# Attention to feed-forward transition: first query quarter projected and normalised inside attention, without the second barrier

## The edit

- Memory homes are given by address (`at`); the attention output `O` is four tiles `Oq`, `h2q` two quarters in turn instead of all four, and `xb`, `xsq`, `rstd`, `nmr` are one per quarter. The eight PSUM banks of the last phase are named `bank`.
- The barrier between attention and projection is gone; semaphores take its place.
- The eight projection tiles of quarter 0 run inside attention blocks 29 and 30 (of 0 to 31), their residuals, copies and squares on VectorE there, their moments as 16 matmuls in block 31, and the normalising of halves 0 and 1 on VectorE in block 31. ScalarE makes the reciprocal deviation between two exponentials of block 31.
- The weight quantiser's steps (`YB`) are dealt out anew: 11 for 10 in most blocks, 8 for 7 in each fourth, none in the last two.
- The remaining 24 tiles have four PSUM banks in turn instead of two, the moments of a quarter are made in one go, and the quantiser's pieces 0 and 1 and the normalising of halves 2 and 3 are spread over the tiles from `jj` = 11 on.
- Halves 4 and 5 are normalised in up 1, halves 6 and 7 in up 2; each piece waits only for its own half.

```diff
-    YB = ([(1, 1, 1, 2, 2, 2, 1) if b % NQS < NQS - 1 else (1, 1, 1, 1, 1, 1, 1) for b in range(NB - NQS)]
-          + [(1, 2, 1, 2, 2, 2, 2)] * NQS)
+    YB = ([(1, 2, 1, 2, 2, 2, 1) if b % NQS < NQS - 1 else (1, 1, 1, 1, 1, 1, 2) for b in range(NB - NQS)]
+          + [(1, 2, 1, 2, 2, 2, 2), (1, 1, 1, 1, 1, 1, 2), (0,) * 7, (0,) * 7])
...
+    OUT_MM = {NB - 3: (0,) * 13 + (5, 5, 6), NB - 2: (3,) * 16}
...
# plan()
-                if pieces[i][0] == "x" and not all(("n", k) in ends for k in ((pieces[i][1],) if pieces[i][1] < 2 else range(4, 8))):
+                if pieces[i][0] == "x" and ("n", pieces[i][1]) not in ends:
...
-                if queue and not (pending and len(pending) > 1):
+                if queue and len(pending) < (1 if queue[0][0] == "n" else 2):
...
-        for jj in range(KC * NQS):
+        push_x(0)
+        push_x(1)
+        for k in (2, 3):
+            queue.append(("n", k))
+        for jj in range(KC, KC * NQS):
             slot = ("p", jj)
             count[slot] = 0
-            if jj in (12, 14, 20, 22):
-                queue.append(("n", (12, 14, 20, 22).index(jj)))
-                finish(slot)
-            if jj == 23:
-                push_x(0)
-                push_x(1)
-            if jj >= 23:
-                for _ in range(2):
-                    step(slot)
+            if jj >= KC + 3:
+                step(slot)
...
-                if q == 0:
-                    queue.extend(("n", k) for k in range(4, 8))
                 if q < 3:
+                    if q:
+                        queue.extend(("n", k) for k in (2 * q + 2, 2 * q + 3))
                     push_x(2 * q + 2)
...
# ScalarE, in attention
+                if b == NB - 1 and kt == 17:
+                    for i in range(2):
+                        e.wait_ge(d_pws[i], 16 * (NWP // 2))
+                    square_of_mean(0)
+                if b == NB - 1 and kt == 21:
+                    rstd_of(0)
-        barrier(e, 2)
...
# ScalarE, behind attention
-        for jj in range(KC * NQS):
+        modulate(0)
+        modulate(1)
+        for jj in range(KC, KC * NQS):
             qs, oc = divmod(jj, KC)
-            moments(jj)
-            if qs >= 1 and oc == 2:
+            copies(jj)
+            if qs >= 2 and oc == 4:
+                square_of_mean(qs - 1)
+            if qs >= 2 and oc == 5:
                 rstd_of(qs - 1)
             after(("p", jj))
+        square_of_mean(NQS - 1)
         rstd_of(NQS - 1)
...
# VectorE, in attention
+            if b == NB - 2:
+                for jj in (1, 2):
+                    residual(jj)
+                    copies(jj)
+                for _ in side:
+                    pass
+            if b == NB - 1:
+                residual(7)
+                copies(7)
...
+            elif b < NB - 2:
+                if b == NB - 3:
+                    add_bias(0)
...
+                if b == NB - 3:
+                    residual(0)
+                    copies(0)
+            elif b == NB - 2:
+                for jj in (3, 4):
+                    residual(jj)
+                    copies(jj)
+                scale_block(b - 1)
+                residual(5)
+                copies(5)
+                add_bias(1)
+                residual(6)
+                copies(6)
+            else:
+                scale_block(b - 1)
+                variance2(0)
+                mean_rstd2(0)
+                for k in range(2):
+                    for _ in normalise(k):
+                        pass
         evict_block(NB - 1)
-        barrier(e, 2)
...
+        def copies(jj):
+            xs = x_own[:, jj, 0:QS]
+            e.drain()
+            e.tensor_copy(xb[0][:, jj, :], xs)
+            e.tensor_tensor(xsq[0][:, jj, :], xs, xs, ALU.mult).then_inc(s_xb, 1)
...
# TensorE, in attention
+                if b in OUT_MM:
+                    k = sum(OUT_MM[b][:j]) + (sum(OUT_MM[NB - 3]) if b == NB - 2 else 0)
...
+                    while k < end:
+                        hi = min(end, KC * (k // KC + 1))
+                        out_project(k // KC, k % KC, k % KC + hi - k)
+                        k = hi
+                if b == NB - 1 and 3 <= j < 7:
+                    moments(0, 2 * (j - 3), 2 * (j - 2))
...
# TensorE, behind attention
-        barrier(e, 2)
...
-        for jj in range(KC * NQS):
-            out_project(jj)
-            if jj >= 2:
-                moments(jj - 2)
-        moments(KC * NQS - 2)
-        moments(KC * NQS - 1)
+        for jj in range(KC, KC * NQS):
+            out_project(jj, 0, KC)
+            if jj % KC == 2 and jj > 2 * KC:
+                moments(jj // KC - 1, 0, KC)
+        moments(NQS - 1, 0, KC)
```

More of the change, by code:

```diff
@@ L135, in build, with at @@
     scr2 = kb[1][:].bitcast(F32).rearrange("p (r k) -> p r k", r=2)
-    with contextlib.ExitStack() as m3:
[L137 to L148, removed]
+    def at(kb_at, name, shape, dt):
+        with contextlib.ExitStack() as m:
+            if kb_at:
+                sb(f"under_{name}", [P, 256 * kb_at], F32, m)
+            return sb(name, shape, dt, m)
@@ new lines, in build @@
+    Oq = [at(lo, f"O{i}", [P, KC, QS], BF16) for i, lo in enumerate((1, 25, 9, 17))]
+    vb = [at(33 + 8 * i, f"vb{i}", [P, KT, P], BF16) for i in range(2)]
+    pbuf = [at(49 + 2 * i, f"pb{i}", [P, 1024], BF16) for i in range(NPB)]
+    so = [at(61 + 2 * i, f"so{i}", [P, QS], F32) for i in range(2)]
+    ss = at(65, "ss", [P, QS], F32)
+    rb = [at(67 + 2 * i, f"rb{i}", [P, QS], F32) for i in range(2)]
+    wtile = [at(71 + 8 * i, f"wtile{i}", [P, QN], F32) for i in range(2)]
+    wqp = at(87, "wqp", [P, QN], F32)
@@ new lines, in build @@
+    wqs = [at(95 + 2 * i, f"wqs{i}", [P, 512], F32) for i in range(2)]
+    wout = [at(99 + 4 * i, f"wout{i}", [P, QN], BF16) for i in range(2)]
+    hq = [at(lo, f"hq{i}", [P, FIC, QS], BF16) for i, lo in enumerate((41, 1))]
+    h2q = [at(lo, f"h2q{i}", [P, KC, QS], BF16) for i, lo in enumerate((33, 63))]
+    qt = [at(71 + 8 * i, f"qt{i}", [P, QN], F32) for i in range(2)]
+    qa = [at(87 + 4 * i, f"qa{i}", [P, QN], BF16) for i in range(3)]
+    qs_ = [at(103 + 2 * i, f"qs{i}", [P, 512], F32) for i in range(2)]
@@ L149, in build @@
+    xb = [at(lo, f"xb{i}", [P, KC, QS], BF16) for i, lo in enumerate((33, 41, 1, 41))]
+    xsq = [at(lo, f"xsq{i}", [P, KC, QS], BF16) for i, lo in enumerate((79, 49, 63, 49))]
+    rstd = [at(lo, f"rstd{i}", [P, QS], F32) for i, lo in enumerate((99, 25, 29, 99))]
+    nmr = [at(lo, f"nmr{i}", [P, QS], F32) for i, lo in enumerate((101, 27, 31, 101))]
+    silu_sb = sq
+    with contextlib.ExitStack() as m3:
         s_ps = [psum(f"s_ps{i}", P, 1024, m3) for i in range(2)]
@@ L152, in build @@
     with contextlib.ExitStack() as m6:
[L153 to L172, removed]
+        bank = [psum(f"bank{i}", P, QS, m6) for i in range(8)]
+    ring = [bank[i] for i in (6, 7, 0, 1, 2, 3, 4, 5)]
     WP = ([(src[:, :, 256 * j:256 * (j + 1)], 8, 256, wq_dr[2 * j + u])
@@ L221, in build @@
     d_pw, d_pws = sems("d_pw", 2), sems("d_pws", 2)
-    s_pq, s_pwq, d_xr = sem("s_pq"), sem("s_pwq"), sem("d_xr")
+    s_pq, s_pwq, d_xr = sem("s_pq"), sem("s_pwq"), sems("d_xr", 2)
     d_wpj, s_pj, s_pjev = sem("d_wpj"), sem("s_pj"), sem("s_pjev")
@@ L261, in plan @@
         size = {"n": 2, "f": 4, "b": 3}
+        ends[("n", 0)] = ends[("n", 1)] = None
         def push_x(k):
@@ L356, in build, with place_x @@
     PIECES, ORDER, COUNT, BESIDE = plan()
+    MODS = {item[1]: 2 + sum(o[0] == "n" for o in ORDER[:j]) for j, item in enumerate(ORDER) if item[0] == "f"}
     NTH = [sum(p[0] == PIECES[i][0] for p in PIECES[:i]) for i in range(len(PIECES))]
+    moment_ps = [(bank[6], bank[7]), (bank[4], bank[5])]
+    def place_x(k):
+        return h2q[k // 2 % 2][:, :, 256 * (k % 2):256 * (k % 2 + 1)]
     def place(i):
         kind, k, n, w, c0, m = PIECES[i]
-        return h2q[:, :, w * k:w * (k + 1)] if kind == "x" else hq[k % 2][:, c0:c0 + n, w * m:w * (m + 1)]
+        return h2q[k // 2 % 2][:, :, w * (k % 2):w * (k % 2 + 1)] if kind == "x" else hq[k % 2][:, c0:c0 + n, w * m:w * (m + 1)]
     def banks():
@@ L452, in prog_sync @@
                 for s in range(2 * (b - NB + 4), 2 * (b - NB + 5)):
-                    e.dma_start(x_own[:, :, SL * s:SL * (s + 1)], x_in[s]).then_inc(d_xr, 16)
+                    e.dma_start(x_own[:, :, SL * s:SL * (s + 1)], x_in[s]).then_inc(d_xr[s // 2], 16)
             for i in range(NWP):
@@ L460, in prog_sync @@
             e.wait_ge(d_pws[i], 16 * (NWP // 2))
-        e.wait_ge(d_xr, 16 * NQS)
-        barrier(e, 2)
         gather_sums(NB - 1)
+        e.wait_ge(s_S, KT * NB)
         def load_gu(n):
@@ L495, in prog_sync @@
         e.wait_ge(d_out, 16 * 4 * KC)
-        barrier(e, 3)
+        barrier(e, 2)
     def prog_gpsimd(e):
@@ L644, in prog_scalar, with square_of_mean, rstd_of @@
         barrier(e, 1)
+        def square_of_mean(qs):
+            e.wait_ge(s_st, qs + 1)
+            if qs == 3:
```

(176 more changed lines are left out.)

## What the kernel has to compute

```python
# x: (4, 4096, 1024); 16 heads of 64; feed-forward width 2816
mod = (silu(c) @ wmod).reshape(4, 6, 1, 1024)
sa, ca, ga, sb, cb, gb = (mod[:, i] for i in range(6))
ga = sign(ga) * max(abs(ga), 0.25); gb = sign(gb) * max(abs(gb), 0.25)
h = layernorm(x) * (1 + ca) + sa
x = x + ga * (softmax_attention(h @ w_qkv) @ w_proj + b_proj)
h = layernorm(x) * (1 + cb) + sb                 # LN2
# fp4(): blocks of 16 along the last dim, scaled by max/6, rounded to the E2M1 grid
u = silu(fp4(h) @ fp4(w_gate).T) * (fp4(h) @ fp4(w_up).T)
x = x + gb * (fp4(u) @ fp4(w_down).T)
```

## The kernel as it stood

| | before |
|---|---|
| median of 3 runs | 2073.29 us (2068.78 to 2165.58) |
| the profiled execution's own time | 2072.65 us |
| its span (slowest core, core 1) | 2071.1 us |
| spans of the eight cores | 2063.1 to 2071.1 us |
| busy TensorE / VectorE / ScalarE | 1781.1 / 1582.0 / 1416.8 us |
| granted TensorE clock, median of either die | 0.955, 0.956 |

### One profiled run, no edit

The page is one execution under the profiler, slowest core; times in us unless marked ns, Lnnn a source line. Parts: engine busy times, 40 slices in busy tenths (PEclk is TensorE's granted clock), DMA queues, the critical chain, the costliest instruction groups (busy, mean ns, idle before and its releaser), DMA issues.

```text
span 2071.1 us, 31653 instructions; the slowest of 8 cores (2063.1 to 2071.1 us)
## 1 busy us (share of the span) xinstructions
PE 1781.1 (86%) x10416; PEld 627.0 (30%) x10416; DVE 1582.0 (76%) x1713; ACT 1416.8 (68%) x1504; POOL 64.8 (3%) x103
## 2 busy tenths in 40 slices
PE   1499999999999999999999977885877895796878
PEld 0144333222222332323322222231332332332333
DVE  2788588777777776868778688757798999995891
ACT  2666499999999999999999998765632322321310
POOL 0000000000000000000000000000000000000001
PEclk8699999999999999999999999997998998998998
DMA  9455554222223222233122274100433342343333
GB/s 256 146 133 133 144 177 164 73 73 72 69 67 83 88 71 70 73 78 93 39 92 73 69 179 142 57 6 21 129 115 102 102 148 92 116 141 114 102 122 132
DMA packets 99388, 215.10 MB, mean 104 GB/s; under 512 B 51872, under 2 KB 52128, under 8 KB 94112
## 3 DMA queue, kind: packets, MB, share of 16 engines
q1 hardware_dynamic: 82352, 140.73, 22.4%
q0 software_dynamic: 16304, 68.16, 11.7%
q10 hardware_dynamic: 576, 4.19, 0.7%
HBM read 186.98 MB, written 34.47 MB: 107 GB/s over the span
## 4 chain that ended last, share of the span: by engine, by line
PE 53%; DVE 19%; DVEq 13%; ACT 6%; DMA 4%; issue 4%; ACTq 1%; SPq 0%; POOLq 0%
PE s_ps L1279 13%; PE pv_ps L1299 11%; PE aux L1209 11%; PE sm_ps L1312 7%; PE v_ps L1194 5%; ACT pb L656 4%; DVEq L1118 4%; DVEq L1087 3%; DVE qt L1117 3%; DVE qt L1120 2%; DMA wm<-wmod 2%; DVE qa L1102 2%; PE pj_ps L1363 2%; DVEq L1103 2%; DVE qa L1086 1%
## 5 line engine op out<-in xcount | busy, mean ns | idle before, releaser
L656 ACT ACTIVATE pb<-s_ps,negc 128x1024 bf16<-128x1024 f32 x1024 | 1049.6, 1125 | 33.8 <-PE s_ps L1281 24.3
L1279 PE MATMUL s_ps<-qb,kb 64*128 64x512 bf16 x1024 | 394.5, 385 | 39.7 <-ACT pb L656 29.5
L1281 PE MATMUL s_ps<-qb,kb 64*128 64x512 bf16 x1024 | 398.0, 389 | 0.0
L1299 PE MATMUL pv_ps<-pb,vb 128*64 128x512 bf16 x2048 | 321.7, 394 | 14.3 <-DVE so L960 13.6
L1209 PE MATMUL aux<-h,wqk 128*128 128x512 bf16 x768 | 282.4, 389 | 0.0
L695 ACT ACTIVATE qa<-qt 128x2048 bf16<-128x2048 f32 (+1 forms) x32 | 57.7, 1803 | 219.3 <-DVE qt L1105 219.3
L1312 PE MATMUL sm_ps<-pb,ones 128*32 128x512 bf16 x2048 | 205.5, 391 | 0.0
L1406 PE MATMUL dn_ps<-h2q,wgu 128*128 128x512 bf16 x704 | 162.5, 387 | 36.6 <-DVE hq L1136 21.3
L1279 PEld LDWEIGHTS s_ps<-qb,kb 64*128 64x128 bf16 x1024 | 94.8, 93 | 308.4 <-issue 306.7
L1209 PEld LDWEIGHTS aux<-h,wqk 128*128 128x128 bf16 x768 | 72.5, 96 | 206.1 <-issue 194.7
L745 DVE TENSOR_REDUCE wqs<-wtile 128x256 f32<-128x2048 f32 (+2 forms) x34 | 120.5, 3544 | 6.2 <-DMA wq_dr<-wout 4.8
(11 more groups left out here) (142 smaller groups left out, 2326.0 us busy)
## 6 DMA issues: line engine op xcount, KB each, us to landing
wgu<-wq_dr SPq DMA_DIRECT2D x44, 1024.0 KB, 5.0
wd<-wq_dr SPq DMA_DIRECT2D x41, 512.0 KB, 4.1
xs<-x SPq DMA_DIRECT2D x8, 2048.0 KB, 11.9
wtile<-wmod POOLq DMA_DIRECT2D x16, 1024.0 KB, 6.3
wq_dr<-wout SPq DMA_DIRECT2D x32, 512.0 KB, 3.5
wtile<-wgate POOLq DMA_DIRECT2D x11, 1024.0 KB, 8.5
wtile<-wup POOLq DMA_DIRECT2D x11, 1024.0 KB, 8.5
wtile<-wdown POOLq DMA_DIRECT2D x10, 1024.0 KB, 8.7
```

What stands on the lines that cost most here:

```text
L656: e.activation(pbuf[G % NPB][:], s_ps[G % 2][:], AF.Exp, bias=negc[pp % 2][:], scale=0.125).then_inc(s_E, 1)
L1279: e.matmul(s_ps[G % 2][:, 0:512], kb[u][0:64, P * kt:P * (kt + 1)], qb[u][0:64, QS * qs:QS * (qs + 1)], start=True, stop=True, tile_positi ...
L1281: e.matmul(s_ps[G % 2][:, 512:1024], kb[u][64:128, P * kt:P * (kt + 1)], qb[u][64:128, QS * qs:QS * (qs + 1)], start=True, stop=True, tile ...
L1299: i = e.matmul(pv_ps[64 * hi:64 * hi + 64, :], vb[pp % 2][:, kt + u, 64 * hi:64 * hi + 64], pbuf[(G + u) % NPB][:, QS * hi:QS * (hi + 1)], ...
```

## A guess before measuring

ScalarE's exponentials were taken to pace attention and VectorE the feed-forward, with no engine full between. From 2073 us, 43 saved between the stages, 1 added, feed-forward unchanged: 2031 us, range 2006 to 2058.

## Measured

The kernel now needs 1.4% more time.

The kernel after takes 2100.91 us (median of 4 runs, lowest 2099.49) beside 2072.18 us before: ratio 1.0142, 95% interval 1.0119 to 1.0165. It is slower by 1.4%, where 2031 us was forecast. The profiled span is 2099.9 us (core 2) beside 2071.1 us; the eight cores lie between 2092.3 and 2099.9 us, the granted clock of the dies is 0.945 and 0.946 (0.955 and 0.956 before).

What follows compares the result with a forecast made beforehand.

Steps and rivals of the forecast that it cites:

- What bounds the kernel: ScalarE's exponentials pace attention at about 1 us a key tile, VectorE paces the feed-forward; between them no engine is full.
- attention, forecast as about even: Attention: 8 to 11 us of lengthening and most of a 13.6 us TensorE wait going about cancel.
- The first: Attention: 64 projection and 16 moment matmuls, with three ScalarE steps between exponentials, lengthen it by 8 to 11 us.
- The second: Attention's last blocks: with quantiser steps moved forward, most of TensorE's 13.6 us wait for VectorE's eviction goes.
- The prediction's own way to a slower kernel: VectorE behind projection tiles in blocks 29 to 31: attention +25 us, normalising in up 1, 2 +30 us; 2085 us.
- The stretch between the stages: From attention's barrier to the first up matmuls: 115 us shrink to 72 us, saving 43 us.
- the hand-overs: Between attention and feed-forward: waits between engines bring about 60 us of VectorE or ScalarE work to 72 us.
- The feed-forward: Feed-forward: same VectorE work (six pieces, four halves to normalise), only in other stages, so no change.

## Afterwards

### Why the prediction was wrong

**What bounds the kernel: right.** Attention is paced by ScalarE's exponentials at about 1 us a key tile, and between attention and feed-forward no engine was full.

**The step that failed: attention, forecast as about even, grew by 39.1 us.** The forecast had two terms. The first, 8 to 11 us for 64 projection and 16 moment matmuls and three ScalarE steps in the last blocks, was right: with the new deal of quantiser steps alone in the kernel before, the last three blocks took 97.2 us, with the moved work too they took 107.3. The second was wrong in sign. Moving quantiser steps into earlier blocks was to free TensorE from most of 13.6 us of waits for VectorE's evictions; what the steps would cost in the blocks that took them was put at nothing, without a reason given. The main cause of the measured slowdown is this deal: alone, in the kernel before, it made the kernel 31 us slower (2103.5 us beside 2072), 29.1 us of it in attention, with block lengths near those of the whole change up to block 28. With the old deal put back (and the last three weight pieces cast instead of quantised, so that the steps still end in time) the changed kernel took 2070 to 2072 us. The prediction's own way to a slower kernel looked for the loss in blocks 29 to 31, with VectorE late behind the output projection's tiles; these became 1.6 us shorter.

**How 2 us more of VectorE work cost more than 2 us.** VectorE's busy time in a fourth block rose from about 22.4 to 24.6 us, and it had stood idle there for 12.5 to 14.4 us. But a second quantiser step came to stand between the last tile of queries and keys and the small reductions that bound the next pair of heads. TensorE and, behind it, the exponentials waited for it: 3.31 us in block 7 instead of 0.86, followed by granted clocks of 0.65 and 0.61 in the next 9 us, and a block of 40.3 us instead of 36.3. With the deal alone the fourth blocks up to 23 grew by 16.1 us. With the added step at the block's start instead, the changed kernel ended attention 11.5 us sooner and took 2086.3 us, 14.6 us less. The Trainium skill tells in "TensorE: Matmul & The Clock Gate", section "HAM oscillation — how this bites in real kernels", of a kernel whose TensorE waits for a DMA between bursts of matmuls: the clock falls over the wait, and the next burst starts at the lower clock. The trace agrees, here behind waits for VectorE: a fourth block with a wait of 1.66 us and a clock of 1.00 behind it grew by 1.7 us, one with 1.84 us and 0.62 by 3.2 us.

The other part lies in blocks 26 to 28, 19.6 us longer with the deal alone (123.3 beside 103.7): the pieces of `w_down` came into blocks 26 and 27, which still hold tiles of queries and keys, where they had begun in block 29. Quantising one of them takes two or three lane shuffles of 0.73 us and a reciprocal of 3.35 us, where a piece before them takes one of 0.44 us and one of 1.74 us; TensorE waited 2.98 us for a tile in block 26. The bunch at the load of `x_own` moved from block 29 to block 28, and with it TensorE's wait for an eviction (12.8 us after, 13.6 before). The relief of blocks 29 to 31 with the deal alone, 11.6 us, is less. How these 19.6 us divide between the pieces' kind, their number and the transfers was not tried.

**The stretch between the stages: right in direction, mis-sized.** It was forecast to shrink by 43 us, to 72, and shrank by 25.6, to 89.7. The busy times were near the forecast (57.4 us of VectorE and 52.4 of ScalarE for about 60 each, 61.3 of TensorE for 52); the term that was too small is the hand-overs, the time beyond VectorE's own work, given 12 us and worth 32. The last of them is plain in the trace: a reciprocal deviation queued on ScalarE behind modulations holds VectorE, the last residual comes late, and TensorE waits 16.2 us for the last square before its moments.

**The feed-forward: forecast unchanged, 15.3 us longer.** VectorE's work is indeed the same, 514.5 us busy before and 514.8 after. It waits more: from the first up matmul to the end of down 1, a part that became 13.6 us longer, its waits for ScalarE sum up to 14.7 us before and 32.9 after. The longest lines of before, then of after, in the waits of VectorE:

```profile
DVE qa L1086 <- ACT qa L706: 5.4, 1, 5.4
DVE hq L1136 <- ACT sq L727: 4.0, 2, 2.6
DVE rstd L1053 <- ACT rstd L677: 3.7, 1, 3.7
```

```profile
DVE rstd L1021 <- ACT rstd L655: 8.6, 1, 8.6
DVE qa L1140 <- ACT qa L722: 8.1, 3, 3.7
DVE hq L1190 <- ACT sq L748: 8.0, 6, 1.8
DVE qa L1140 <- ACT h2q L703: 6.6, 2, 3.3
```

The last quarter's deviation is late at the start (8.6 us), and up 0, which no longer normalises four halves, is only 3.1 us shorter from first to last product; up 1 and up 2, where the prediction's slower case had put up to 30 us, are 4.9 and 6.5 us longer, and the quantiser waits 6.6 us for modulations. That these waits make the feed-forward longer is read from the trace, not shown by a run: with the normalising of two halves moved from up 0 to up 1 in the kernel before, the time did not change (2072.1 to 2075.9 us, ratio 0.9997). Which part of the change makes the 15.3 us stays open.

### What to carry to other kernels

An engine's idle time per block does not say where in the block a filler step may stand: the fourth blocks had the most idle time of VectorE, over 12 us each, and with one step more block 11, for one, grew by 5.2 us. Before dealing work in, find the short reductions that another engine waits for in order, and count the steps that stand in front of them. When work is moved into a stage, price the work that must make room for it as well, block by block and by its kind; here the moved work cost 10 us, as forecast, and the room made for it 29. Emptying a stretch in which engines hand over to each other brings less than the busy times promise, as long as the order within each queue keeps the hand-overs.

### What was not expected of the hardware

A small transfer behind large ones was slow: with two 2 MB loads issued just ahead of it, a 512 KB store of quantised weights took 18.0 us, beside a median of 3.4 us for that kind from issue to landing. In the kernel before the two stores behind such loads took 18.7 and 17.9 us. In the chain of waits of the kernel after:

```profile
1242.04 18.02 DMA wq_dr<-wout
```

One wait of 3.3 us for a reduction went with a granted clock of 0.65 and then 0.61 over the next 9 us. In attention that lower clock shows in the block's length: of the seven fourth blocks, the three whose clock stayed at 1.00 grew by their wait alone (0.2 to 1.7 us), the four whose clock fell by 3.2 to 5.6 us.
